# One added GpSimd wait and a new call order on four engines of a fused cross-attention kernel

## What was changed

GpSimd's `context_lo(0)` waits, besides, for `v_v3`, which VectorE sets once it has scaled the weights of the first softmax. The four engines' call lists get a new order. No operation and no transfer is added or taken away; the order of the transfers' issue stays.

```diff
 def context_lo(h):                     # GpSimd
     pool.wait_ge(a_cT, h + 1)
+    if h == 0:
+        pool.wait_ge(v_v3, 1)
     g.tensor_tensor(cT_lo[:, b, :], last_keys(h), cT_hi[:, b, :].bitcast(fp32),
                     ALU.subtract).then_inc(p_cT, 1)
...
 GpSimd, both parts
     context_lo(0)
     stats(0)
-    norm_scale(0)
     row_scale(0)
     mask_bias(0)
+    values_lo(0)
+    norm_scale(0)
     mask_bias(1)
+    mask_bias(2)
     context_lo(1)
-    values_lo(0)
-    mask_bias(2)
     general = is_general(nc.gpsimd)
     with pool.If(general == 0):
+        mask_bias(3)
         stats(1)
         row_scale(1)
-        mask_bias(3)
         values_lo(1)
+        stats2(0)
         norm_scale(1)
-        stats2(0)
...
 ScalarE, first part
     exp0(0, 0)
     context_in(0, 0)
+    context_in(1, 0)
     exp0(0, 1)
-    context_in(1, 0)
-    context_hi(0)
     exp0(0, 2)
     weights0()
+    values_hi(0)
     gate_weights_in()
     bias_hi()
-    values_hi(0)
+    context_hi(0)
...
     exp0(1, 0)
+    queries_in(0, 0)
     exp0(1, 1)
-    queries_in(0, 0)
...
 ScalarE, second part, which runs once the mask is known (of many moves)
-    values_hi(1)
     exp_tile(0)
...
-    second_hi(0)
-    second_hi(1)
     probs_hi(0)
+    exp_tile(4)
     probs_hi(1)
-    exp_tile(4)
...
     probs_hi(9)
-    probs_hi(10)
+    second_hi(0)
     queries_hi(1, 0, 0)
     queries_hi(1, 0, 1)
-    output_hi(3)
+    values_hi(1)
+    probs_hi(10)
...
 VectorE, first part
     maxima0(1, 0)
     hat(0)
+    rows_in(0)
     maxima0(1, 1)
-    rows_in(0)
...
 VectorE, second part (of many moves)
-    output_lo(0)
     reciprocals(4)
...
     normalise(10)
+    output_lo(0)
+    output_lo(1)
...
 TensorE, first part
     filler(4)
     scores0(0, 0)
+    context_T(0, 1)
     context_T(0, 0)
-    context_T(0, 1)
...
     scores0(1, 0)
+    scores0(1, 1)
     gate_rows(1)
-    scores0(1, 1)
-    scores0(1, 2)
     gate_bias(1)
     rows1(0)
+    scores0(1, 2)
     queries1(0, 0, 0)
...
 TensorE, second part (of many moves)
+    probs_T(0)
     score_tile(5)
-    probs_T(0)
     probs_T(1)
```

More of the change, by code:

```diff
@@ L638, in fast @@
                 exp_tile(3)
-                second_hi(0)
-                second_hi(1)
                 probs_hi(0)
+                exp_tile(4)
                 probs_hi(1)
-                exp_tile(4)
                 exp_tile(5)
+                probs_hi(2)
+                probs_hi(3)
                 exp_tile(6)
-                probs_hi(2)
+                gates_tanh()
+                probs_hi(4)
                 exp_tile(7)
-                probs_hi(3)
-                probs_hi(4)
-                gates_tanh()
                 gate(1)
@@ L654, in fast @@
                 probs_hi(6)
-                output_hi(0)
                 squares(1)
@@ L659, in fast @@
                 exp_tile(9)
-                outputs_in(2)
+                output_hi(0)
                 rows_in(1)
-                output_hi(1)
                 probs_hi(7)
                 exp_tile(10)
-                output_hi(2)
                 exp_tile(11)
+                output_hi(1)
+                outputs_in(2)
                 exp_tile(12)
@@ L672, in fast @@
                 probs_hi(9)
-                probs_hi(10)
+                second_hi(0)
                 queries_hi(1, 0, 0)
                 queries_hi(1, 0, 1)
-                output_hi(3)
+                values_hi(1)
+                probs_hi(10)
                 probs_hi(11)
                 probs_hi(12)
+                output_hi(2)
                 outputs_in(3)
@@ L681, in fast @@
                 queries_hi(1, 1, 1)
+                probs_hi(13)
                 exp_tile(14)
-                probs_hi(13)
+                exp_tile(15)
                 outputs_in(4)
-                exp_tile(15)
                 exp_tile(16)
                 exp_tile(17)
+                exp_tile(18)
                 outputs_in(5)
-                exp_tile(18)
-                exp_tile(19)
-                rms(0)
+                output_hi(3)
                 probs_hi(14)
                 probs_hi(15)
+                exp_tile(19)
                 exp_tile(20)
@@ L696, in fast @@
                 exp_tile(21)
+                rms(0)
                 probs_hi(16)
@@ L700, in fast @@
                 exp_tile(22)
-                second_hi(2)
                 exp_tile(23)
-                exp_tile(24)
-                exp_tile(25)
                 outputs_in(6)
@@ L707, in fast @@
                 probs_hi(20)
+                exp_tile(24)
+                exp_tile(25)
                 outputs_in(7)
@@ L710, in fast @@
                 probs_hi(22)
+                values_in(0, 1)
                 probs_hi(23)
-                values_in(0, 1)
+                second_hi(1)
                 outputs_in(8)
+                exp_tile(26)
                 probs_hi(24)
-                exp_tile(26)
                 exp_tile(27)
+                second_hi(2)
                 probs_hi(25)
@@ L722, in fast @@
                 outputs_in(11)
+                second_hi(3)
                 values_in(1, 0)
-                rms(1)
-                second_hi(3)
                 values_in(1, 1)
                 rows2_in(0)
+                rms(1)
                 hidden_in(0, 0)
@@ L1056, in fast @@
             def fast():
+                masked(0)
                 queries_lo(0, 1, 1)
-                masked(0)
                 masked(1)
@@ L1066, in fast @@
                 reciprocals(1)
+                masked(4)
                 normalise(2)
                 normalise(3)
-                masked(4)
                 masked(5)
@@ L1072, in fast @@
                 probs_lo(1)
+                reciprocals(2)
                 contexts0_in()
+                normalise(4)
                 masked(6)
+                contexts0_T_in(1)
+                probs_lo(2)
                 masked(7)
[L1076 to L1080, removed]
                 gate_sum()
-                reciprocals(3)
                 probs_lo(3)
                 probs_lo(4)
+                reciprocals(3)
                 gated(1)
+                normalise(5)
                 normalise(6)
@@ L1104, in fast @@
                 normalise(8)
-                normalise(9)
                 reciprocals(5)
                 probs_lo(7)
+                normalise(9)
                 normalise(10)
+                output_lo(0)
+                output_lo(1)
+                reciprocals(6)
                 normalise(11)
-                reciprocals(6)
                 normalise(12)
@@ L1114, in fast @@
                 probs_lo(9)
-                probs_lo(10)
                 queries_lo(1, 0, 0)
                 queries_lo(1, 0, 1)
-                output_lo(1)
-                masked(14)
+                probs_lo(10)
                 probs_lo(11)
                 probs_lo(12)
+                masked(14)
                 queries_lo(1, 1, 0)
@@ L1126, in fast @@
                 probs_lo(13)
+                reciprocals(7)
                 masked(17)
+                normalise(14)
                 masked(18)
-                reciprocals(7)
-                normalise(14)
+                reciprocals(8)
                 normalise(15)
-                reciprocals(8)
+                normalise(16)
                 masked(19)
+                normalise(17)
                 masked(20)
-                normalise(16)
+                probs_lo(14)
+                probs_lo(15)
                 reciprocals(9)
-                normalise(17)
                 masked(21)
-                masked(22)
                 normalise(18)
                 normalise(19)
-                probs_lo(14)
-                probs_lo(15)
                 values_lo(0, 0)
+                masked(22)
                 masked(23)
@@ L1147, in fast @@
                 probs_lo(17)
+                masked(24)
+                reciprocals(10)
+                masked(25)
+                normalise(20)
+                probs_lo(18)
                 output_lo(2)
-                masked(24)
                 output_lo(3)
-                masked(25)
-                reciprocals(10)
                 reciprocals(11)
-                probs_lo(18)
-                normalise(20)
                 normalise(21)
+                probs_lo(19)
+                normalise(22)
                 reciprocals(12)
-                normalise(22)
                 normalise(23)
-                probs_lo(19)
                 probs_lo(20)
                 normalise(24)
-                normalise(25)
+                masked(26)
                 probs_lo(21)
                 probs_lo(22)
+                normalise(25)
                 probs_lo(23)
-                masked(26)
                 masked(27)
+                values_lo(0, 1)
                 probs_lo(24)
-                values_lo(0, 1)
                 reciprocals(13)
@@ L1174, in fast @@
                 probs_lo(25)
+                second_lo(0)
                 probs_lo(26)
```

(31 more changed lines are left out.)

## The program it belongs to

```python
# layer 0: gated cross-attention, x (32,56,256), memory = ctx (32,1500,128)
memory_proj = einsum('bme,de->bmd', memory, W_mem)
attn = softmax(einsum('bnd,bmd->bnm', x, memory_proj) / sqrt(256))
memory_context = einsum('bnm,bmd->bnd', attn, memory_proj)
gate = sigmoid(concat([x, memory_context]) @ W_gate.T + b_gate)
x = rmsnorm(x + gate * memory_context) * norm_w
# layer 1: 16 heads of 64 over the same memory, with a mask
q = layernorm(x) @ Wq * 64 ** -0.5
k, v = split(memory @ Wkv)
sim = where(mask, finfo.min, q @ k.T)
x = x + tanh(attn_gate) * (softmax(sim) @ v) @ Wo
x = x + tanh(ff_gate) * gelu(layernorm(x) @ W1) @ W2
```

## Baseline

| what | value |
| --- | --- |
| time, median of 3 (lowest, highest) | 114.12 us (113.27, 114.34) |
| the profiled execution's own time | 113.24 us |
| its span on the slowest core (range of the 8 cores) | 111.4 us (110.2 to 111.4) |
| PE busy | 105.2 us (94%) |
| DVE busy | 78.5 us (70%) |
| ACT busy | 66.3 us (60%) |
| POOL busy | 20.7 us (19%) |
| share of PE in the chain that ended last | 92% |
| granted clock of TensorE, mean | 1.00 |

### One profiled run, no edit

How to read it: one execution, slowest core, us unless ns; L and a number is a source line. 1 busy time by engine, 2 the same in 40 slices (tenths; PEclk the granted TensorE clock), 3 DMA queues, 4 the chain that set the end, 5 groups by cost and what they waited for, 6 DMA issues and landing times.

```text
span 111.4 us, 2446 instructions; the slowest of 8 cores (110.2 to 111.4 us)
## 1 busy us (share of the span) xinstructions
PE 105.2 (94%) x854; PEld 94.0 (84%) x854; DVE 78.5 (70%) x217; ACT 66.3 (60%) x167; POOL 20.7 (19%) x35
## 2 busy tenths in 40 slices
PE   6999999977999999999999999999999989999980
PEld 6975788425998888999999899899999969999970
DVE  0355876484139989999999699999997668751420
ACT  5004762205877779596996679979596376245400
POOL 6000060051998000029700000000000040300000
PEclk9999999999999999999999999999999999999999
DMA  3989999999715503700007300000000000000011
GB/s 58 295 275 300 326 304 311 334 336 358 260 56 156 221 6 91 291 0 0 0 0 250 132 0 0 3 6 0 0 3 0 6 0 0 0 3 6 3 53 53
DMA packets 3338, 12.52 MB, mean 112 GB/s; under 512 B 373, under 2 KB 762, under 8 KB 2938
## 3 DMA queue, kind: packets, MB, share of 16 engines
q1 hardware_dynamic: 3322, 12.32, 34.4%
HBM read 12.06 MB, written 0.26 MB: 111 GB/s over the span
## 4 chain that ended last, share of the span: by engine, by line
PE 92%; DVE 3%; issue 1%; POOL 1%; ACT 0%; DVEq 0%; ACTq 0%
PE ps L1409 9%; PE ps L1368 7%; PE ps L1471 6%; PE ps L1396 5%; PE ps L1288 5%; PE ps L1316 5%; PE ps L1424 4%; PE ps L1398 4%; PE ps L1397 4%; PE ps L1425 4%; PE ps L1426 4%; PE ps L1246 4%; PE ps L1382 4%; PE ps L1295 3%; PE ps L1276 2%; PE ps L1454 2%
## 5 line engine op out<-in xcount | busy, mean ns | idle before, releaser
L531 ACT ACTIVATE ctxT<-ctxT,cmin 128x375 f32<-128x375 f32 x28 | 16.9, 606 | 1.8 <-DVE cmin L926 1.8
L943 DVE TENSOR_TENSOR pT_lo<-ps,pT_hi 125x384 fp32r<-125x384 f32 x28 | 14.4, 548 | 1.7 <-ACT pT_hi L540 1.5
L926 DVE CUSTOM_DVE_ANT_0 ctxT<-ps,mbias 128x375 f32<-128x375 f32 x28 | 14.6, 542 | 1.3 <-issue 0.8
L540 ACT ACTIVATE pT_hi<-ps 125x384 fp32r<-125x384 f32 x28 | 12.5, 488 | 2.4 <-PE ps L1409 1.6
L1409 PE MATMUL ps<-ident,ctxT 128*125 128x128 f32 x84 | 12.0, 274 | 0.0
L1424 PE MATMUL ps<-pT_hi,cn_hi 125*128 125x256 f32 (+1 forms) x36 | 11.6, 321 | 0.1
L1409 PEld LDWEIGHTS ps<-ident,ctxT 128*125 128x125 f32 x84 | 11.2, 187 | 0.2
L1425 PE MATMUL ps<-pT_lo,cn_hi 125*128 125x256 f32 (+1 forms) x36 | 10.8, 300 | 0.0
L1426 PE MATMUL ps<-pT_hi,cn_lo 125*128 125x256 f32 (+1 forms) x36 | 10.8, 300 | 0.0
L937 DVE TENSOR_SCALAR ctxT<-ctxT,rsum 128x375 f32<-128x375 f32 x28 | 10.4, 408 | 0.2
L1396 PE MATMUL ps<-cT_hi,q_hi 128*128 128x376 f32 x28 | 10.4, 372 | 0.0
(11 more groups left out here) (152 smaller groups left out, 250.0 us busy)
## 6 DMA issues: line engine op xcount, KB each, us to landing
ctxT<-in_ctxt SPq DMA_DIRECT2D x6, 500.0 KB, 9.5
ctx<-in_ctx SPq DMA_DIRECT2D x2, 768.0 KB, 20.1
wq<-in_wq SPq DMA_DIRECT2D x2, 512.0 KB, 16.7
ctxT<-in_w SPq DMA_DIRECT2D x1, 1024.0 KB, 7.0
wo<-in_wo SPq DMA_DIRECT2D x1, 1024.0 KB, 5.9
wq<-in_w SPq DMA_DIRECT2D x1, 1024.0 KB, 6.0
ctx<-in_nat SPq DMA_DIRECT2D x1, 512.0 KB, 9.8
wkT<-in_wkt SPq DMA_DIRECT2D x1, 512.0 KB, 17.9
```

The costliest lines, as they stand in the source:

```text
L531: nc.scalar.activation(v, v, ACT.Exp, bias=cmin[:, n:n + 1], scale=-1.0, accum_out=sums[:, n:n + 1]).then_inc(a_exp, 1)
L926: v.tensor_tensor_reduce(out=sc[:, n % RING, :], in0=ps[:, SB[n % 2], ODD:ODD + CH], in1=mbias[:, b, :], scale=-1.0, scalar=-NEG, op0=ALU. ...
L943: v.tensor_tensor(pT_lo[0:KP, u % 2, :, cols], transposed(n), pT_hi[0:KP, u % 2, :, cols].bitcast(fp32), ALU.subtract).then_inc(v_pT, 1)
```

## Forecast, written ahead of the run

The prediction took TensorE to bound the kernel nearly everywhere, leaving only its idle time before the first query projection to win. Sum: 114.1 - 0.8 = 113.3 us, between 112.3 and 114.6.

## On the chip

Faster: a run takes 1.1% less time than it did.

The kernel after takes 112.41 us (111.81 to 112.56, 4 runs), the kernel before beside it 113.69 us (113.20 to 114.34): a ratio of 0.9885, 95% interval 0.9847 to 0.9923, or 1.28 us less.

The account below looks back on a forecast made before the run.

Parts of the forecast that it names:

- Where TensorE is busy 53.93 of 54.00 us, a new order can save nothing, only lose: Between 34 and 88 us TensorE is full, VectorE almost up to 60 us, so no gain is possible there.
- 0.8 us saved ahead of the query projection: Scores moved behind the transposes cover ScalarE's lnT eviction; the first query projection starts at 26.0 instead of 26.83 us.
- The added wait costs nothing: GpSimd's first low part is held back some 2.5 us, but TensorE reads it only from 34 us; priced at nothing.
- The conversions moved later on ScalarE keep slack: ScalarE's conversions, placed later in its list, still have time to spare; no cost counted.
- The way to the other side: Where VectorE is nearly full, TensorE waits for tiles two or three times, 0.6 us each: 115.3 us; over 1% slower 0.09.

## Afterwards

### Why the prediction was right, and where it was wrong

The prediction said 113.3 us, between 112.3 and 114.6, from 0.8 us saved in one place. The kernel took 112.41 us, 1.28 us less than the kernel before beside it. The direction and one of the two places were right, but the larger sure part of the gain came from where the prediction had ruled it out. That the range holds the time, by 0.11 us, has some luck in it: the sum was short by the gain of the tile loop and started from 114.1 us, where the kernel before measured 113.69 us beside the kernel after. The prediction had put 0.57 on a change within 1% and 0.34 on a larger gain; it was 1.15%.

**The main cause.** The change gains in two places. The larger is the tile loop, from the first score tile to the second half's attention output: TensorE took 57.13 us for it instead of 57.81 us. With the new order in the tile loop alone it was 57.13 to 57.15 us in all eight cores and the ratio of the times 0.9875 (0.9796 to 0.9953), so that part alone reproduces the measured gain within its interval. The other place is the stretch between the first gate product and the first query projection: 6.15 us after, and before 6.35 us on the cores where a load landed in time and up to 7.13 us on the others (median 6.75 us, 6.61 us in the mean of the 40 cores of five kernels with the old early order on TensorE). With the new early order on TensorE, VectorE and ScalarE alone the ratio was 0.9958 (0.9923 to 0.9993). The stretches thus give 0.68 us for certain, 0.20 us in the undisturbed early stretch, and some 0.2 us more, by the mean, where the load is late; how the 1.28 us of the slowest core divide between them is not shown more closely.

**"Where TensorE is busy 53.93 of 54.00 us, a new order can save nothing, only lose": this step failed.** It took the busy share for work done. After, TensorE was busy 54.00 of 54.00 us and ran 451 matmuls in that window, 34 to 88 us, instead of 446. Waits of 0.14 to 0.32 us lay inside the busy spans; the distances from one matmul's start to the next show four of them, 0.86 us together, that the new order takes away but for 0.03 us, and two new ones of 0.08 us. One was isolated. In the kernel before, GpSimd's memsets of pad columns followed a power at once and ran while VectorE scaled the rows for the next transposes. The scaling took 0.80 us instead of 0.41 us. Swapping two GpSimd calls, so that another power came in between, brought it to 0.41 us and took 0.21 us off the tile loop. The Trainium skill, in the page "SBUF — State Buffer", section "Who interferes with whom", says that VectorE in a mode that uses two port pairs contends with GpSimd for the pair they share, and that whichever issues first holds it for its whole instruction. The trace agrees in part. The 0.80 us are the 0.41 us of the operation plus the 0.40 us from its start at 89.61 us to the end of GpSimd's second memset at 90.01 us. But that memset is recorded to start 0.09 us after VectorE's operation, a third memset overlaps the operation's end, and the power that GpSimd ran there after the swap (0.59 us) covered the scaling and did not slow it. GpSimd's spans are rough in this profile, and no run here shows in which mode VectorE worked; what is shown is that the memsets cost 0.39 us and the power none. The other three waits were read from the two traces and not isolated. Moving the one score tile that closes the largest of them, with nothing else changed, made the tile loop 0.50 us longer: a gate product then waited 0.42 us for a copy by VectorE, whose list was unchanged, and 0.27 us appeared later. I take this part of the gain to belong to lists that fit each other; what each other move gives is not shown.

**"0.8 us saved ahead of the query projection": right in kind and near in size on the core it was read from, but not a gain of every core.** The prediction saw 0.56 us of idle time to be won ahead of the third score block and 0.69 us ahead of the projection, estimated 0.3 us from GpSimd making the row's power ahead of the norm's, and had the projection start 26.0 - 19.7 = 6.3 us after the gate product; it was 6.15 us. The 0.56 us, read off the slowest core, were a late load: the keys of that block landed at 24.34 us and the block started at 24.43 us. Over the 40 cores of the five kernels with the old early order on TensorE the stretch took 6.35 us where the load landed up to 3.85 us after the gate product, and one for one longer where it landed later. The new order puts that block behind the transposes and stayed at its least for landings up to 4.97 us after. So on that core the gain was 7.13 - 6.15 = 0.98 us, and on an undisturbed one 6.35 - 6.15 = 0.20 us. These 0.20 us need both parts of the change: with the new early order on TensorE, VectorE and ScalarE but the old one on GpSimd the stretch was 6.38 us, with GpSimd's alone 6.35 us, and with all four 6.15 us. That the two powers are what counts in GpSimd's list is read from the traces (the transposes waited 0.77 us with the old list and 0.54 us with the new one) and not isolated.

**"The added wait costs nothing": right.** In the kernel after it is never the last to end: ScalarE's high part, moved later in its list, ended 1.0 to 2.0 us after the event waited for. So it was ScalarE's move that put the first low part back, from 13.9 to 17.7 us on one and the same core. Where ScalarE's list was left as it was, the wait did act, from 13.9 to 16.3 us, and the stretch up to the query projection stayed at 6.35 us. So the added wait neither cost nor gained.

**"The conversions moved later on ScalarE keep slack": true, but it missed what one of them is for.** The new GpSimd list puts the second half's low part from 29.6 to 31.8 us over the cores to 34.0 to 36.2 us, and the issue of the last weight's load, which waits for it, from 31.4 to 33.7 us to 35.9 to 38.1 us. In the kernel before, ScalarE's first conversion of that weight already waited 0.69 us for the load on one core. With GpSimd's early list new and the rest as before, it waited 4.4 us on the slowest core and the kernel took 118.5 us against 113.3 us. In the kernel after, the load landed at 40.6 to 44.0 us and the conversion started at 56.5 to 57.6 us, with over 12 us to spare. No run moved this conversion alone; that its move is what saves these 5 us is read from the waits. The prediction followed the first low part and not the second.

**The way to the other side**, TensorE waiting for masked or normalised tiles in the new interleaving, did not occur: no wait over 0.2 us is in the tile loop after that wasn't there before.

### What to carry to other kernels

An engine at 100% busy by its spans can still wait where one instruction overlaps the next. Count its instructions in a window, or take start-to-start distances against the least one of the same pair, before you rule out a gain. A new order of several engines' lists is one change: the early part alone cost 4.3%, the tile loop's part alone gained 1.3%, and one of its moves made alone lost 0.5 us in the tile loop. Before a wait is counted as a gain, see whether it is there on every core and what ended it: the 0.56 us here were a load that landed late on 18 of 40 cores. Follow a delayed call to every semaphore that it feeds, the transfers' too, and to the first reader behind them.

### What the runs showed of the hardware

- Two of VectorE's operations grew beside a GpSimd operation. The row scaling L972 (one tensor from SBUF) took 0.80 us beside memsets, and 0.41 us beside a power of 128x1 elements. A subtraction of two SBUF tensors, 128x512, took 2.00 us in the kernel before beside GpSimd's 1.85 us subtraction, and 0.68 us in the kernel after, where the two no longer meet. Core 0 of the kernel before:

```profile
51.39 1.85 POOL L337 TENSOR_TENSOR cn_lo<-ctx,cn_hi 125x768 fp32r<-125x768 f32 x1
51.79 2.00 DVE L955 TENSOR_TENSOR wo_lo<-wo,wo_hi 128x512 fp32r<-128x512 f32 x1
```

  No run isolated what these 1.3 us cost; VectorE's busy time fell from 78.5 to 77.0 us from before to after.
- With the new early lists alone, TensorE worked 0.09 us in 4 us, and its granted clock was 0.50 of full (the 1.2 GHz level) from 46.4 to 52 us. On this core TensorE waited 3.96 us for VectorE and the tile loop was 64.71 - 57.81 = 6.9 us longer.
- The scatter of a kernel's start, 19.1 to 20.4 us over the cores of one execution, is as large as the whole gain. The tile loop repeats to 0.05 us over the cores of the kernel after and to 0.21 us before, and only cuts at TensorE's own starts showed the parts of this change apart. A stretch that holds a load needs more than one trace: five traces with the same early order gave medians from 6.35 to 6.75 us.
